# The loads of the second tile's activations move to GpSimd's DMA queue, with a semaphore each

**Trace summary.** How to read it: one execution, slowest core, us unless ns; L and a number is a source line. 1 busy time by engine, 2 the same in 40 slices (tenths; PEclk the granted TensorE clock), 3 DMA queues, 4 the chain that set the end, 5 groups by cost and what they waited for, 6 DMA issues and landing times.

```text
span 5888.9 us, 60909 instructions; the slowest of 8 cores (5877.9 to 5888.9 us)
## 1 busy us (share of the span) xinstructions
PE 5128.5 (87%) x24388; PEld 2360.0 (40%) x24388; DVE 718.1 (12%) x943; ACT 445.3 (8%) x801; POOL 1.6 (0%) x9
## 2 busy tenths in 40 slices
PE   1999763999999999999739996649999999999995
PEld 1444331444444444444324443324444444444442
DVE  3000326000000000000240004250000000000003
ACT  1000122000000000000110002210000000000001
POOL 0000000000000000000000000000000000000000
PEclk8999886999999999999859997969999999999998
DMA  3555320555555554555535552215555555545554
GB/s 115 149 152 151 93 65 17 153 153 152 153 153 152 153 153 125 142 142 143 171 116 151 152 151 70 72 34 153 152 152 153 153 152 153 153 123 143 142 143 133
DMA packets 402606, 785.66 MB, mean 133 GB/s; under 512 B 44832, under 2 KB 53024, under 8 KB 399264
## 3 DMA queue, kind: packets, MB, share of 16 engines
q1 hardware_dynamic: 400032, 751.74, 44.2%
q10 hardware_dynamic: 2304, 30.04, 1.3%
HBM read 764.83 MB, written 16.78 MB: 133 GB/s over the span
## 4 chain that ended last, share of the span: by engine, by line
PE 87%; DVE 7%; ACT 3%; DMA 2%; issue 1%; DVEq 0%; ACTq 0%; SPq 0%
PE pA L74 30%; PE pB L74 30%; PE pC L74 11%; PE pD L74 11%; DVE ssum L74 3%; PE pO L74 2%; PE pT L74 2%; DVE r L74 2%; ACT p_bf L74 1%; DVE stage_tm L74 1%; ACT stage_pf L74 1%; DMA r<-xs 1%; ACT stage_dn L74 1%; DVE p_bf L74 0%; DMA ring<-conv_s 0%
## 5 line engine op out<-in xcount | busy, mean ns | idle before, releaser
L74 PE MATMUL pA<-xln,ring 128*128 128x512 bf16 x5056 | 1117.6, 380 | 23.8 <-DMA ring<-conv_s 23.8
L74 PE MATMUL pB<-xln,ring 128*128 128x512 bf16 x5056 | 1113.0, 379 | 0.0
L74 PEld LDWEIGHTS pA<-xln,ring 128*128 128x128 bf16 x5056 | 494.5, 98 | 628.3 <-issue 30.3
L74 PEld LDWEIGHTS pB<-xln,ring 128*128 128x128 bf16 x5056 | 493.6, 98 | 601.5
L74 PE MATMUL pC<-xln,ring 128*128 128x512 bf16 x2752 | 608.0, 379 | 0.0
L74 PE MATMUL pD<-xln,ring 128*128 128x512 bf16 x2752 | 608.0, 379 | 0.0
L74 PE MATMUL pB<-hidden,ring 128*128 128x512 bf16 x2752 | 599.2, 379 | 0.0
L74 PE MATMUL pA<-hidden,ring 128*128 128x512 bf16 x2752 | 599.2, 379 | 0.0
L74 PE MATMUL pT<-id_b,stage_tm 128*128 128x128 bf16 x640 | 72.6, 305 | 416.8 <-DVE stage_tm L74 415.3
L74 PEld LDWEIGHTS pD<-xln,ring 128*128 128x128 bf16 x2752 | 269.3, 98 | 324.6
L74 PEld LDWEIGHTS pC<-xln,ring 128*128 128x128 bf16 x2752 | 269.3, 98 | 324.7
(11 more groups left out here) (106 smaller groups left out, 1698.2 us busy)
## 6 DMA issues: line engine op xcount, KB each, us to landing
ring<-gu_s SPq DMA_DIRECT2D x1032, 256.0 KB, 2.6
ring<-dn_s SPq DMA_DIRECT2D x640, 256.0 KB, 2.7
ring<-conv_s SPq DMA_DIRECT2D x576, 256.0 KB, 2.6
ring<-gu_s SPq DMA_DIRECT2D x344, 288.0 KB, 2.7
ring<-pj_s SPq DMA_DIRECT2D x64, 256.0 KB, 2.6
out<-r ACTq DMA_DIRECT2D x8, 2048.0 KB, 6.7
ring<-dn_s SPq DMA_DIRECT2D x64, 224.0 KB, 2.5
r<-xs ACTq DMA_DIRECT2D x4, 2048.0 KB, 8.3
```

Source lines behind the costliest of these rows:

```text
L74: r = getattr(eng, meth)(*args, **kwargs)
```

**Timings so far.**

| | before |
|---|---|
| median of 3 runs | 5892.33 us (5889.0 to 6080.09) |
| the profiled execution, its own time | 5890.56 us |
| its span, slowest core (3) | 5888.9 us |
| spans of the 8 cores | 5877.9 to 5888.9 us |
| PE busy | 5128.5 us (87%) |
| DVE busy | 718.1 us (12%) |
| ACT busy | 445.3 us (8%) |
| granted TensorE clock, mean of the core | 0.947 |
| PE, DVE busy in 2907 to 2961 us | 0.38 us, 49.01 us |
| PE, DVE busy in 2961 to 2980 us | 0.00 us, 0.52 us |
| PE, DVE busy in 2980 to 3066 us | 21.48 us, 56.96 us |

**Task.**

```python
x = x + layernorm(attn(layernorm(x)))   # x: (2, 4096, 4096) float32
x = x + layernorm(ffn(layernorm(x)))

# attn: conv of width 3 over tokens (4096 -> 3*1024), split into q, k, v;
#       projections, 16 heads of 64, causal softmax in blocks of 128 tokens,
#       output projection, then 1024 -> 4096
# ffn:  silu(gate(x)) * up(x), hidden 11008, then down; each with a LoRA term of rank 16
```

**Change tried.** The six loads that bring tile 1's activations go from SyncE's queue to GpSimd's. Each has a semaphore of its own (p0 to p5) instead of the shared y, and each layernorm group of stage A of tile 1 waits for its own load instead of for the count of all six. What each load itself waits for is as it was. GpSimd had no DMA before, and nothing but memsets and selects in the first microseconds.

```diff
+P_SEMS = tuple(f"p{i}" for i in range(6))
+DMA_SEMS = W_SEMS + O_SEMS + P_SEMS + ("x", "y")
...
             else:
-                xv = [("y", nxt_y_all)] * 6
+                xv = nxt_xv
...
                 if t + 1 < NT:
                     if g == 0:
-                        nxt_xv[0] = ("y", p.op("sy", "dma_start", halo[:, 0:D],
+                        nxt_xv[0] = ("p0", p.op("gp", "dma_start", halo[:, 0:D],
                                          xs[nrow0: nrow0 + 128, :],
                                          waits=(("te", p.cnt["te"]),),
-                                         inc="y"))
-                        nxt_xv[5] = ("y", p.op("sy", "dma_start", halo[:, D:2 * D],
+                                         inc="p0"))
+                        nxt_xv[5] = ("p5", p.op("gp", "dma_start", halo[:, D:2 * D],
                                          xs[nrow0 + 5 * 128: nrow0 + 6 * 128, :],
-                                         inc="y"))
-                    nxt_xv[g + 1] = ("y", p.op("sy", "dma_start", r[:, g * D:(g + 1) * D],
+                                         inc="p5"))
+                    ps_ = P_SEMS[g + 1]
+                    nxt_xv[g + 1] = (ps_, p.op("gp", "dma_start", r[:, g * D:(g + 1) * D],
                                          xs[nrow0 + (g + 1) * 128: nrow0 + (g + 2) * 128, :],
-                                         waits=((O_SEMS[g], p.cnt[O_SEMS[g]]),), inc="y"))
-            nxt_y_all = p.cnt["y"]
+                                         waits=((O_SEMS[g], p.cnt[O_SEMS[g]]),), inc=ps_))
...
         p.op("sy", "nop",
-             waits=tuple((s, p.cnt[s]) for s in O_SEMS)
+             waits=tuple((s, p.cnt[s]) for s in O_SEMS + P_SEMS)
```

More of the change, by code:

```diff
@@ L37 @@
 O_SEMS = tuple(f"o{i}" for i in range(4))
-DMA_SEMS = W_SEMS + O_SEMS + ("x", "y")
+P_SEMS = tuple(f"p{i}" for i in range(6))
+DMA_SEMS = W_SEMS + O_SEMS + P_SEMS + ("x", "y")
 class Prog:
@@ L45, in __init__ @@
         self.cnt = dict(x=0, y=0, te=0, ve=0, sc=0, gp=0)
-        for s in O_SEMS:
+        for s in O_SEMS + P_SEMS:
             self.cnt[s] = 0
@@ L216, in build_nc @@
     sems = {}
-    for s in W_SEMS + O_SEMS + ("x", "y", "te", "ve", "sc", "gp"):
+    for s in W_SEMS + O_SEMS + P_SEMS + ("x", "y", "te", "ve", "sc", "gp"):
         sems[s] = es.enter_context(nc.semaphore("sem_" + s))
```

**After the run.** Run time stayed within half a per cent, down by 0.34%.

The changed kernel takes 5872.5 us (median of 13 runs) against 5891.16 us for the kernel before, taken anew beside it (13 runs): 18.7 us, or 0.3%, less. The ratio is 0.9966 with a 95% interval of 0.9956 to 0.9977, which is 20 us (14 to 26 us). So the gain is some 19 to 20 us, and which of these it is stays open.

What follows compares the result with a forecast made beforehand. TensorE bounds most of the span, but VectorE's layernorms and transfers bound the seam; removing store, load and gaps gives 5892.3 - 18.8 = 5873.5 us, stated as 5872 because profiled and lowest runs lie below the median, range 5865 to 5883.

Steps and rivals of the forecast that it cites:

- What bounds the seam: Between the two token tiles, VectorE's layernorms and the transfers between them set the time; TensorE has almost nothing to do.
- The sum: Before tile 1's first layernorm, store 10.05 us, load 8.61 us and gaps leave the path: 18.8 us, 5892.3 to 5873.5.
- The cover: Last store and load run beneath tile 1's layernorms; last block wanted some 60 us after 2960.7, there after 19.
- The price of the queue: Moving the six loads to GpSimd's queue should cost little, since every load has tens of microseconds of slack.
- The way to the other side: GpSimd's transfers wait while VectorE streams tile 0; first layernorm at about 2985, 5.5 us later; kernel about 5898 us.

**Why the prediction was right.**

**The main cause.** The kernel became 18.7 us faster by its medians (5891.16 to 5872.5 us) and 20 us by the ratio, 0.9966 with an interval of 0.9956 to 0.9977, because VectorE no longer waits, between the two tiles, for the last of six loads when it needs only the first. That wait was 18.9 us on the slowest core of the profile before, 16.3 to 20.7 us over the eight cores with a mean of 18.7, and is gone on all of them. With the six separate semaphores alone, and the loads left on SyncE's queue, the slowest core of a die whose granted clock was 0.946 or more took 5867.7 us, against 5887.2 us before and 5868.1 us with the whole change. With the move to GpSimd's queue alone it took 5891.9 us: the other half of the diff has no part in the gain.

**What bounds the seam.** The prediction said that between the tiles VectorE's layernorms and the transfers between them set the time, not TensorE, although TensorE is busy for 87% of the span. It held: in the 19 us before the first layernorm of tile 1 (2961 to 2980 us) TensorE had been busy for 0.00 us and VectorE for 0.52, and with the busy time of both unchanged over the span, the kernel became shorter by the wait.

**The sum.** The prediction took the store (10.05 us), the load after it (8.61 us) and the gaps around them off the path, 18.8 us, and came to 5872 us. Measured was 5872.5 us, 18.7 us less. That the numbers agree within 1 us is in part luck: the ratio stands for 20 us with an interval of 14 to 26, and the wait was 18.7 us only in the mean of the cores. The sum could be taken whole because nothing else ended at that time: the halo block had landed long before, and the weights' stream restarts only behind the last layernorm of the stage, so from the first layernorm to the first matmul of the convolution it took 85.9 us before and 86.2 us after, in the mean of eight cores. A graded test bears this out. With a semaphore of its own for the first halo block only, so that one group of 12.2 us lies over the wait, the gain was 12.1 us by the die's slowest core (5875.1 us), and 6.3 to 8.2 us of wait stood before the second group on the four cores of the die read. One number was misread: the halo block was said to have landed some 35 us before the last residual was ready; by the trace its load, issued at 2907.73, took 9.8 us and landed 43 us before, which changes nothing.

**The cover.** It said that the work beneath which the last store and load now run is long enough. It is, but with less room than was said at one point. The last load was put at 19 us behind the last residual; it landed after 22.4 us, since with the loads on the new queue 14.7 us passed from the issue of the last store (2961.32) until the load behind it could be issued (2975.98). The block was wanted after 63.4 us (2961.15 to 3024.58), so 41 us were left and nothing was lost. With only the halo blocks' semaphores separate, when all four blocks are wanted after 24.4 us, the time was still that of the whole change (5868.1 us).

**The price of the queue.** The prediction said that GpSimd's queue should cost little, because every load has tens of microseconds of slack. The time bears out the conclusion; the reason matters. The queue does cost something where it is on the path: with one semaphore for all six loads it made the kernel 4.7 us slower than before (5891.9 against 5887.2 us). The cost came from a side that the prediction did not have: the last store, on ScalarE's queue, took 12.9 us in that kernel (mean of four cores) instead of 10.0 (mean of eight), and the last load behind it was no slower. It is free here only because the same diff took the loads off the path.

**The way to the other side.** It was that GpSimd's transfers cannot start while VectorE streams over tile 0. They did start: the two halo loads, issued at 2908.94 and just after, took 11.2 us in the median while VectorE was busy (48.8 of the 54 us from 2907), against 12.2 us on SyncE's queue, and the first layernorm did not wait for them.

**What to carry to other kernels.**

Where a wait ends at a DMA, look which of the loads the waiting instruction reads: one counter for several loads makes the first consumer wait for the last load, and the gain of splitting it is the wait, up to the work that can be put over it (12.2 us of work gave 12.1 us here, 24.4 us gave all). The Trainium skill ("DMA: Bandwidth & Descriptors", section "Why a DMA increments its semaphore by 16 and not by 1") gives the reason why a shared counter has to be waited out in full: with several loads in flight a partial count does not tell which data has landed, and it advises one semaphore for each; no run here waited on a partial count. When a diff does two things, price each alone: of these two one carried all of the gain and the other was a small loss that happened to be hidden.

**What the runs showed of the hardware.**

Loads on GpSimd's queue slowed the stores beside them, which stayed on ScalarE's queue. The median of a core's four stores of 2 MB at the seam was 7.4 to 9.7 us over the eight cores of before, mean 8.2, and 9.3 to 10.9 us over those of the changed kernel, mean 10.1; the loads of the four blocks took 7.8 to 9.6 us, mean 8.9, and 9.8 to 12.1 us, mean 10.6. The other kernels fall on the same sides: on the four cores of an undisturbed die the stores took 7.3 to 8.4 and 7.9 to 9.9 us in the two kernels with loads on SyncE's queue (a semaphore each; one for the first halo block alone), and 9.2 to 10.2 and 9.8 to 10.5 us in the two with loads on GpSimd's (one semaphore for all; one for each halo block). So the ranges touch, since cores differ by up to 2.3 us with the same queue, but a shift of 1 to 2 us shows in every kernel. In the changed kernel the third block's load and the fourth block's store were issued within 0.2 us of each other (2961.16 and 2961.32) and took 14.7 and 14.1 us; in the kernel before the third load took 9.1 us and the fourth store 10.1, issued 4.2 us apart (2956.42 and 2960.66). Which came first, slower loads that slid over the next store, or a slower sharing between the queues, was not tried and stays open.
